# Attention weights kept in float32 with the nine taps innermost, up to the matmul that spreads them over the channels

## The chip, the cores and the metric

One Trainium2 chip, all 8 cores. The batch of 32 images is split into 4 images per core and the cores don't talk to each other. The metric is the device time of one launch in microseconds, that of the slowest core; lower is better. Within about 0.5% two kernels of this size can't be told apart.

## What is computed

The input is `x` (32, 56, 56, 96). Two residual blocks follow each other; `_gn` is a group norm with 32 groups of 3 channels.

```
x = x + _L0_conv_ref(_gn(x), W_v, W_a, b_a, W_o, b_o)     # outlook attention, 12 heads of 8, 3x3 windows, stride 2
x = x + _L1_conv_ref(_gn(x), w)                            # depthwise 3x3 convolution with the signs of w

# inside the first block
v = x @ W_v                                                # values, unfolded to 3x3 patches with stride 2
a = mean_pool_2x2(x) @ W_a + b_a                           # per 28x28 position and head a 9x9 matrix of logits
a = softmax(a * scale, axis=-1)                            # over the last nine
out = einsum('bnpqk,bnpkd->bnpqd', a, v_patches)           # n heads, p positions, q output tap, k input tap
y = fold(out)                                              # overlapping 3x3 outputs are added up
y @ W_o + b_o
```

## The kernel before

Channels lie on partitions, pixels along the free axis. Each core has four images; images 1, 2 and 3 are worked on whole, in two halves `h` of 14 window rows each, and the fourth (number 0, "shared") rides along: a third of its heads is added to each of the other three images as "riders" on 32 more lanes, so that 96 + 32 = 128 lanes are full. The names `(i, h)` mean image and half.

For each half the steps are: a 2x2 pool (`pa`, `pb`); nine matmuls `log` (L1203) that give the logits of one input tap `k` for 108 rows (9 output taps q x 12 heads) and 392 or 420 positions; `logr` (L612, L614), which copies them from PSUM into `att`, where the nine taps `k` are innermost; the softmax over them (`max` L1080, `sub` L583, `exp` L984, `sum` L1086, `inv` L1092, `mul` L590). Then the weights are multiplied by 4096 (`up` L989) and cut into two float16 parts, `high` (L621, L623: round to float16, written tap-major into `part0`) and `low` (L599: the rest, into `part1`). DMAs of the SP queue carry both parts into `stack[h]` (128 rows, float16), and a copy shifted by one position with them (L734, L739); the riders' rows come from a stash in HBM (`stash` L748, `xstack` L772).

The main work is a loop of 32 slots per half, 192 in all, with two terms each. For a slot, `bcast` (L1227) multiplies `stack` with a 0/1 matrix `sel` and so spreads the head rows over 128 lanes into a PSUM pair `bc`; `product` (L1105, VectorE) multiplies that by the window of the values; `pre` (L886, GpSimd) adds the two products in 125 of the slots; `add` and `addb` (L1244) put one or two of them through `W_o` and accumulate in `acc`. Where two window rows feed a pixel, a term takes two broadcast matmuls, one for each, and 432 are issued in all for 384 terms. `yadd` (L1115) and `xout` (L1001) take `acc` away.

Beside this run the loads and transposes of the next image (`in` L1177), the values (`V` L1211), the second block's taps on VectorE (L1134) and on ScalarE with GpSimd (L1022, L893), the transposes out (`out` L1185), and after the last slot a tail with matmuls for part of the convolution (L1264).

Every engine works through a list written out by hand (`SYNC`, `TENSOR`, `SCALAR`, `VECTOR`, `GPSIMD`). A step waits on semaphores for what it needs and holds up what stands behind it. `bcast` of a slot waits for the `product` two slots before it (two PSUM pairs); the first of a half waits for all DMAs into its `stack[h]`.

Of the kernel before, what the change touches and what calls it, by code (L numbers as in the profile page):

```python
# [59 lines left out]
PARTS = 2  # L60
VARIANTS = TAPS + 1
MAIN = PARTS * VARIANTS * HEADS
STACKED = MAIN + PARTS * VARIANTS * RIDERS
SELS = TAPS + 1
PART_UP = 4096.0
# [21 lines left out]
load:1.0 setup:0.1 load:1.6 load:2.0 load:2.3-5 load:2.2 load:2.6 load:2.1 stash:0.0.0-1 vstash:0.0 xstack:1.0.0-1  # L87
xval:1.0 stack:1.0.0 vstash:0.1 load:3.3 load:3.6 stack:1.0.1 xval:1.1 stash:0.1.0 xstore:1.0.0 load:3.1
xstack:1.1.0 load:3.0 stash:0.1.1 load:3.2 xstack:1.1.1 load:3.5 xstore:1.0.1 load:3.4 xstore:1.0.2 xstack:2.0.0
xval:2.0 xstack:2.0.1 stack:1.1.0 xstore:1.0.3 stack:1.1.1 load:4.6 load:4.0 load:4.3 xstore:1.1.0 load:4.1 load:4.5  # L90
load:4.4 stack:2.0.0 load:4.2 xstore:1.1.1 stack:2.0.1 xstore:1.1.2 xstack:2.1.0 xval:2.1 xstack:2.1.1 xstore:1.1.3
stack:2.1.0-1 xstore:2.0.0-1 store:1.0-2 xstore:2.0.2 xstack:3.0.0 xval:3.0 xstack:3.0.1 xstore:2.0.3 store:1.3
xstore:2.1.0 stack:3.0.0 xstore:2.1.1 store:1.4 stack:3.0.1 store:1.5 xstore:2.1.2 store:1.6 xstack:3.1.0 xval:3.1
xstack:3.1.1 xstore:2.1.3 stack:3.1.0 dload:4.0 xstore:3.0.0 stack:3.1.1 xstore:3.0.1-3 store:2.0 xstore:3.1.0
store:2.1 xstore:3.1.1 store:2.2 xstore:3.1.2 store:2.3-4 xstore:3.1.3 store:2.5-6 store:3.0-6 store:4.0-6
# [3 lines left out]
log:0.0.5 in:1.4 log:0.0.6 in:1.5 in:1.2 log:0.0.8 in:1.6 log:0.0.7 in:1.1 ga0:1 gb0:1 V:0.0.0-1 log:1.0.0-8  # L99
V:0.0.2-3 log:0.1.0-4 V:1.0.0-3 log:0.1.5-6 V:0.1.0-3 log:0.1.7-8 in:2.3 in:2.6 log:1.1.0-4 V:1.1.0-1 bcast:1.0-1  # L100
V:1.1.2-3 log:1.1.5-6 bcast:1.2 log:1.1.7 bcast:1.3 add:1.0 bcast:1.4 add:1.1 bcast:1.5 add:1.2 bcast:1.6 add:1.3
bcast:1.7 add:1.4 bcast:1.8 add:1.5 log:1.1.8 add:1.6 bcast:1.9 add:1.7 bcast:1.10 add:1.8 bcast:1.11 add:1.9
# [155 lines left out]
def steps_of(text):  # L258

    for token in text.split():  # L260
# [3 lines left out]
        for n in range(int(first), int(last or first) + 1):  # L264
            yield (kind, *(int(f) for f in front), n)


def build_program(nc, x, W_v, W_a, b_a, W_o, b_o, w_conv, ident, group, select, out, part_stash, value_stash,
# [4 lines left out]
    with ctx:  # L273
# [111 lines left out]
        for h in range(2):  # L385
            DONE["vstash", SHARED, h] = values_stashed[h], DMAS
            for p in range(PARTS):
                DONE["stash", SHARED, h, p] = stashed[h][p], TAPS * DMAS
# [964 lines left out]
```

## Time and profile before

| | |
|---|---|
| median of 3 runs | 559.07 us (558.99 to 561.13) |
| span of the profiled execution, slowest core (its own time is not listed apart from its span) | 560.3 us |
| spans of the eight cores | 554.7 to 560.3 us |
| TensorE busy | 449.5 us (80%), 1616 matmul records |
| VectorE busy | 477.8 us (85%) |
| ScalarE busy | 352.1 us (63%) |
| GpSimd busy | 397.6 us (71%) |

A float32 matmul of the program stands as two records in the trace (518 records for the 259 matmuls of `add` and `addb`); a float16 one stands as one. The busy time of a matmul row contains a modelled drain that overlaps the next matmul, so the distance between starts, not the duration, tells what a matmul costs the engine.

### The profile page before, as it was taken

The numbers are of one execution on the slowest core, as the hardware profiler recorded it, in microseconds if no ns is written. First come the engines' busy times: TensorE is split into PE (matmuls) and PEld (weight loads), VectorE is DVE, ScalarE is ACT, GpSimd is POOL, SyncE is SP. The second block draws the span as 40 slices with busy tenths as digits, with TensorE's granted clock in tenths as the row PEclk, the third lists the DMA queues.
The fourth block names the chain that finished last, engine by engine and source line by source line (L and its number), as shares of the span: only waits on it lengthen the run. The fifth ranks groups of instructions, "written<-read, shape, count | busy, mean of one in ns | idle before, by whom it ended". The sixth has DMA issues, their size and how long they took to land.

```text
span 560.3 us, 5958 instructions; the slowest of 8 cores (554.7 to 560.3 us)
## 1 busy us (share of the span) xinstructions
PE 449.5 (80%) x1616; PEld 236.9 (42%) x1616; DVE 477.8 (85%) x549; ACT 352.1 (63%) x483; POOL 397.6 (71%) x397
## 2 busy tenths in 40 slices
PE   5855496888856778896978998888977999989972
PEld 3632131334423324452434554444443555556461
DVE  4029999979838866999988999999999999997996
ACT  5597878724472875555687767763696443258774
POOL 5016757557909744879687899897878899981884
PEclk9886856579995877999998999999999999999985
DMA  6320251700453350115222222004412500110022
GB/s 145 79 85 0 74 141 40 181 25 0 78 98 50 70 120 5 37 40 141 39 39 64 69 53 53 13 5 105 105 33 63 128 7 15 32 32 26 13 84 78
DMA packets 24537, 34.52 MB, mean 62 GB/s; under 512 B 3624, under 2 KB 23024, under 8 KB 24368
## 3 DMA queue, kind: packets, MB, share of 16 engines
q1 hardware_dynamic: 24504, 34.14, 26.3%
q8 instruction: 13, 0.21, 0.2%
q14 instruction: 20, 0.16, 0.1%
HBM read 12.54 MB, written 10.29 MB: 41 GB/s over the span
## 4 chain that ended last, share of the span: by engine, by line
PE 32%; DVE 15%; POOL 13%; issue 11%; DMA 6%; ACT 4%; SPq 2%; DVEq 0%; ACTq 0%; POOLq 0%
PE acc L1244 14%; PE bc L1227 7%; DVE prod L1105 6%; POOL prod L886 5%; DMA part_stash<-part 4%; PE bc L1264 4%; PE side L1203 4%; POOL att L590 3%; POOL part L599 3%; DMA stack<-part 2%; DVE strip L1134 2%; ACT part L621 2%; POOL att L583 2%; DVE acc L1134 2%; PE side L1185 1%
## 5 line engine op out<-in xcount | busy, mean ns | idle before, releaser
L1244 PE MATMUL acc<-prod,wo 128*128 128x392 f32 x518 | 209.6, 507 | 14.4 <-POOL prod L886 8.0
L1105 DVE TENSOR_TENSOR prod<-bc,VAL 128x784 f32<-128x784 f32 x192 | 180.1, 961 | 11.7 <-PE bc L1227 10.0
L886 POOL TENSOR_TENSOR prod<-prod 128x392 f32<-128x392 f32 x125 | 130.8, 1058 | 25.4 <-DVE prod L1105 24.8
L1227 PE MATMUL bc<-stack,sel 128*128 128x392 f16 x432 | 108.8, 344 | 34.7 <-DVE prod L1105 27.4
L1244 PEld LDWEIGHTS acc<-prod,wo 128*128 128x128 f32 x518 | 93.8, 193 | 64.2 <-POOL prod L886 18.2
L893 POOL TENSOR_TENSOR X<-X,signed 96x448 f32<-96x448 f32 x80 | 92.7, 1161 | 13.8 <-ACT X L1014 7.7
L1227 PEld LDWEIGHTS bc<-stack,sel 128*128 128x128 f16 x432 | 39.7, 100 | 113.6 <-DVE prod L1105 49.3
L599 POOL TENSOR_TENSOR part<-att,part 108x504 f16<-108x504 f32 (+1 forms) x36 | 57.9, 1617 | 30.8 <-ACT part L621 17.1
L1022 ACT ACTIVATE signed<-XP,taps 96x448 f32<-96x448 f32 x72 | 47.2, 662 | 39.5 <-POOL X L893 39.0
L1203 PE MATMUL side<-pooled,wa 96*108 96x392 f32 (+1 forms) x108 | 57.3, 645 | 13.2 <-ACT VAL L621 6.1
L621 ACT ACTIVATE part<-att 108x1260 f16<-108x1260 f32 (+1 forms) x21 | 50.8, 2431 | 20.9 <-DVE att L590 13.6
L612 ACT ACTIVATE att<-side,ba 108x392 f32<-108x392 f32 (+1 forms) x50 | 47.0, 978 | 22.3 <-PE side L1203 21.8
L1080 DVE TENSOR_REDUCE top<-att 108x140 f32<-108x1260 f32 (+1 forms) x24 | 33.3, 1410 | 30.5 <-ACT att L612 30.5
L590 POOL TENSOR_TENSOR att<-att,top 108x504 f32<-108x504 f32 (+1 forms) x39 | 39.8, 1034 | 25.0 <-ACT top L989 24.9
L599 DVE TENSOR_TENSOR part<-att,part 108x252 f16<-108x252 f32 (+1 forms) x36 | 43.6, 1235 | 14.6 <-DMA part_stash<-part 9.2
L583 POOL TENSOR_TENSOR att<-att,top 108x504 f32<-108x504 f32 (+1 forms) x43 | 44.5, 1051 | 9.4 <-DVE top L1080 9.4
L1211 PE MATMUL side<-XN,wv 96*96 96x392 f32 (+1 forms) x64 | 37.3, 708 | 11.2 <-ACT XN L612 4.5
L1134 DVE SCALAR_TENSOR_TENSOR strip<-XP,taps,strip 96x448 f32<-96x448 f32 x63 | 42.7, 678 | 1.5 <-ACT strip L1007 1.2
L984 ACT ACTIVATE att<-att 108x1260 f32<-108x1260 f32 (+1 forms) x24 | 28.6, 1216 | 17.3 <-POOL att L583 9.8
L590 DVE TENSOR_TENSOR att<-att,top 108x504 f32<-108x504 f32 (+1 forms) x33 | 35.3, 1095 | 4.2 <-ACT top L989 4.1
L1203 PEld LDWEIGHTS side<-pooled,wa 96*108 96x108 f32 x108 | 21.0, 214 | 39.1 <-ACT att L612 15.8
L1086 DVE TENSOR_REDUCE top<-att 108x140 f32<-108x1260 f32 (+1 forms) x24 | 33.3, 1400 | 0.5 <-ACT att L984 0.5
(113 smaller groups left out, 582.2 us busy)
## 6 DMA issues: line engine op xcount, KB each, us to landing
tok_in<-in_x SPq DMA_DIRECT2D x35, 168.0 KB, 3.5
stack<-part SPq DMA_DIRECT2D x18, 275.3 KB
out<-tok_out SPq DMA_DIRECT2D x28, 168.0 KB, 2.1
stack<-part SPq DMA_DIRECT2D x18, 256.9 KB
part_stash<-part SPq DMA_DIRECT2D x6, 275.3 KB
stack<-part_stash SPq DMA_DIRECT2D x18, 91.8 KB
part_stash<-part SPq DMA_DIRECT2D x6, 256.9 KB
stack<-part_stash SPq DMA_DIRECT2D x18, 85.6 KB
```

Source lines behind the costliest of these rows:

```text
L583: ins.tensor_tensor(att[b][:, c, :], att[b][:, c, :], over_taps(top[b][:, c]), ALU.subtract).then_inc(done(engine, step), 1)
L590: ins.tensor_tensor(att[b][:, c, :], att[b][:, c, :], over_taps(top[b][:, c]), ALU.mult).then_inc(done(engine, step), 1)
L599: ins.tensor_tensor(low, a4(i, h)[:, :, r], high, ALU.subtract).then_inc(done(engine, step), 1)
L621: ins = nc.scalar.activation(to, source, ACT.Identity)
L886: nc.gpsimd.tensor_tensor(p[:, 0, :], p[:, 0, :], p[:, 1, :], ALU.add).then_inc(done("gpsimd", ("pre",)), 1)
L893: nc.gpsimd.tensor_tensor(y, y, signed[:, pool_taps.index((i, part, n)) % 2, :, :], ALU.add).then_inc(done("gpsimd", ("ptap",)), 1)
L1022: nc.scalar.activation(signed[:, m % 2, :, :], around(i, part, t), ACT.Identity, scale=sg[:, t:t + 1]).then_inc(done("scalar", ("signed",) ...
L1105: nc.vector.tensor_tensor(prod[:, slot_no(i, g) % PRODUCTS, :, :].rearrange("c a (i j) -> c a i j", j=WIN), b, v, ALU.mult).then_inc(done( ...
L1134: nc.vector.scalar_tensor_tensor(home(i)[:, rows_of_strip(part), :] if last else y, around(i, part, t), sg[:, t:t + 1], y, ALU.mult, ALU.a ...
L1203: nc.tensor.matmul(bank[0:QN, 0:ROWS[h] * WIN], wa[:, k, :, :], pooled[:, 0:ROWS[h], :], start=True, stop=True).then_inc(done("tensor", (" ...
L1227: last = nc.tensor.matmul(banks(i, g)[0:LANES, a, 0:UNIT], sel[:, which, :], stack[h][:, qi, ki * TAPS + kj, si:si + HALF, sj:sj + WIN], s ...
L1244: last = nc.tensor.matmul(acc[0:LANES, 0:UNIT], wo[:, :], prod[:, slot_no(i, g) % PRODUCTS, a, :], start=first, stop=s == LAST[c] and a == ...
```

## The change

The float16 parts go. `att` gets a zero column after each window row, and its float32 contents are what the DMAs copy, in one piece per row (3654 elements in a row). `stack[h]` becomes float32 with 128 rows in two groups of 64 and two blocks; the rows for output row taps 0 and 2 of the window are stacked in the two row groups at positions that match, so that a term with two window rows is one matmul too. The broadcast matmul reads float32 with a step of nine elements (36 bytes) from one position to the next. The steps `up`, `high` and `low` (24, 24 and 72) are gone; the lists `TENSOR` and all others are the same but for these, and `SYNC` has `stash`, `xstack` and `stack` once per half in place of twice. `logr` of a half now waits for the DMAs of the half two before it, which read the same `att`.

```diff
-        att = [sb(f"att{b}", [QN, ROWS[0] * WIN, KK]) for b in range(2)]
+        att = [sb(f"att{b}", [QN, ROWS[0], GRID, KK]) for b in range(2)]
...
-        sel = sb("sel", [STACKED, SELS, LANES], F16)
+        sel = sb("sel", [2 * GROUP_ROWS, 3 * VARIANTS, LANES])
...
-        parts = [sb(f"part{p}", [QN, KK, ROWS[0], GRID], F16) for p in range(PARTS)]
-        stack_n = TAPS * KK * (HALF + 1) * GRID
-        stack_flat = [sb(f"stack{h}", [STACKED, stack_n + stack_n % 2], F16) for h in range(2)]
+        stack = [sb(f"stack{h}", [2 * GROUP_ROWS, 2, BLOCK]) for h in range(2)]
...
-        def second_part(eng, ins, engine, step):
-            _, i, h, k = step
-
-            after(eng, ("high", i, h, k // THIRDS), moved(*half_before(i, h), 1))
-            r = rows_of(h, k)
-            low, high = (parts[p][:, :, r, 0:WIN] for p in (1, 0))
-            ins.tensor_tensor(low, a4(i, h)[:, :, r], high, ALU.subtract).then_inc(done(engine, step), 1)
...
-            after(eng, *each("low", *half_before(i, h, 2), n=NINTHS))
+            after(eng, moved(*half_before(i, h, 2)))
...
-                after(sp, *(each("low", i, h, n=NINTHS) if p else each("high", i, h, n=THIRDS)),
-                      ("bcast", own_before(i), (h + 1) * SLOTS - 1))
...
+                after(sp, *each("mul", i, h, n=NINTHS), ("bcast", own_before(i), (h + 1) * SLOTS - 1))
+                for qi, (group, block, at) in PLACE.items():
+                    r0, nr = piece_rows(h, qi)
+                    r0, n, row = r0 * PIECE_ROW, nr * PIECE_ROW, group * GROUP_ROWS
+                    sp.dma_start(stack[h][row:row + PN, block, at:at + n],
+                                 flat(i, h, slice(qi * PN, (qi + 1) * PN))[:, r0:r0 + n],
+                                 ).then_inc(stacked[h], DMAS)
...
-                    for n, ((si, qi, ki), (sj, qj, kj), which) in enumerate(who):
-                        last = nc.tensor.matmul(
-                            banks(i, g)[0:LANES, a, 0:UNIT], sel[:, which, :],
-                            stack[h][:, qi, ki * TAPS + kj, si:si + HALF, sj:sj + WIN],
-                            start=(n == 0), stop=(n == len(who) - 1))
+                    (_, qi, ki), (sj, _, kj), which = who[0]
+                    group, block, at = PLACE[qi]
+                    heads = sel[:, (2 if len(who) == 2 else group) * VARIANTS + which, :]
+                    at += ki * TAPS + kj
+                    pieces = stack[h][:, block, at:at + (HALF - 1) * PIECE_ROW + (sj + WIN - 1) * KK + 1]
+                    pieces = bass.AP(pieces.tensor, pieces.offset + sj * KK,
+                                     [pieces.ap[0], [PIECE_ROW, HALF], [KK, WIN]])
+                    last = nc.tensor.matmul(banks(i, g)[0:LANES, a, 0:UNIT], heads, pieces, start=True, stop=True)
```

TensorE's list at the first slots of image 1, half 0, before (`bc` is the broadcast, `acc` the matmul through `W_o`, `side` the logits and values):

```order
L1227 MATMUL bc<-stack,sel 128x392 x2
L1244 MATMUL acc<-prod,wo 128x392
L1227 MATMUL bc<-stack,sel 128x392 x4
L1244 MATMUL acc<-prod,wo 128x392
L1227 MATMUL bc<-stack,sel 128x392 x4
L1244 MATMUL acc<-prod,wo 128x392
L1227 MATMUL bc<-stack,sel 128x392 x3
L1244 MATMUL acc<-prod,wo 128x392
```

and the same place in the changed kernel:

```order
L1205 MATMUL bc<-stack,sel 128x392 x2
L1219 MATMUL acc<-prod,wo 128x392
L1205 MATMUL bc<-stack,sel 128x392 x2
L1219 MATMUL acc<-prod,wo 128x392
L1205 MATMUL bc<-stack,sel 128x392 x2
L1219 MATMUL acc<-prod,wo 128x392
L1205 MATMUL bc<-stack,sel 128x392 x2
L1219 MATMUL acc<-prod,wo 128x392
```

Nothing moves; the slots with three or four broadcasts have two, which are now float32. On the SP queue, this stood between the riders' rows of image 2, half 0, and the rest of image 1, half 1 (`stack<-part_stash` are riders, `stack<-part` the image's own rows):

```order
L772 DMA stack<-part_stash 4x11745 x3
L772 DMA stack<-part_stash 4x9x434
L778 DMA VAL<-value_stash 32x1829
L772 DMA stack<-part_stash 4x11745 x3
L772 DMA stack<-part_stash 4x9x434
L734 DMA stack<-part 36x9x406
L739 DMA stack<-part 12x3x405
```

and this now:

```order
L755 DMA VAL<-value_stash 32x1829
L749 DMA stack<-part_stash 4x3654 x3
L749 DMA stack<-part_stash 4x3645
L749 DMA stack<-part_stash 4x3654 x3
L749 DMA stack<-part_stash 4x3645
L749 DMA stack<-part_stash 4x3654 x3
L749 DMA stack<-part_stash 4x3645
L763 DMA sum_stash<-XN 32x392
L713 DMA stack<-att 36x3393
L716 DMA stack<-att 12x3384
```

The riders of a half take 12 DMAs in place of 8, its own rows 6 in place of 12.

## Rows read from the trace of the kernel before

**Rows 1.** The page: span, busy time and share of each engine.
```profile
span 560.3 us, 5958 instructions; the slowest of 8 cores (554.7 to 560.3 us)
PE 449.5 (80%) x1616; PEld 236.9 (42%) x1616; DVE 477.8 (85%) x549; ACT 352.1 (63%) x483; POOL 397.6 (71%) x397
```

**Rows 2.** Busy time in windows: PE, PEld, DVE, ACT, POOL, granted clock, DMA.
```profile
440.00:460.00 20.00, 19.93 (x76) 10.52 (x75) 19.99 (x29) 7.48 (x12) 19.86 (x20) 1.00 0.23 52
460.00:480.00 20.00, 20.00 (x85) 11.38 (x84) 19.89 (x28) 8.20 (x13) 19.86 (x20) 1.00 0.06 15
120.00:500.00 380.00, 324.95 (x1201) 169.20 (x1201) 346.29 (x385) 223.83 (x294) 306.38 (x295) 0.96 0.25 54
```

**Rows 3.** TensorE's timeline from 320 us: start, duration, records.
```profile
320.20 0.56 PE L1185 MATMUL side<-idn,X 96*112 96x96 f32 x4
320.61 0.51 PE L1227 MATMUL bc<-stack,sel 128*128 128x392 f16 x2
320.95 1.48 PE L1244 MATMUL acc<-prod,wo 128*128 128x392 f32 x4
322.27 0.51 PE L1227 MATMUL bc<-stack,sel 128*128 128x392 f16 x2
```

**Rows 4.** Groups by shape on PE, 111 to 500 us: busy, mean ns, idle before.
```profile
L1244 PE MATMUL acc<-prod,wo 128*128 128x392 f32 x516 | 208.7, 507 | 14.4 <-POOL prod L886 8.0 <-DVE X L1115 3.7 <-ACT XN L1001 1.8
L1227 PE MATMUL bc<-stack,sel 128*128 128x392 f16 x432 | 108.8, 344 | 34.7 <-DVE prod L1105 27.4 <-issue 7.0
L1203 PE MATMUL side<-pooled,wa 96*108 96x392 f32 x44 | 19.7, 538 | 1.7 <-ACT att L612 1.7
L1203 PE MATMUL side<-pooled,wa 96*108 96x420 f32 x36 | 17.7, 601 | 4.2 <-ACT att L612 3.7 <-ACT pooled L612 0.6
L1211 PE MATMUL side<-XN,wv 96*96 96x392 f32 x24 | 11.4, 576 | 1.4 <-ACT spill L954 1.4
L1177 PE MATMUL side<-idn,tok_in 112*96 112x112 f32 x76 | 10.1, 259 | 0.0
L1211 PE MATMUL side<-XN,wv 96*96 96x448 f32 x12 | 7.0, 690 | 0.9 <-ACT X L943 0.9
L1185 PE MATMUL side<-idn,X 96*112 96x96 f32 x44 | 6.2, 263 | 0.0
L1272 PE MATMUL side<-att,wo 96*96 96x392 f32 x14 | 5.8, 492 | 0.0
```

**Rows 5.** Groups by shape, whole span: ScalarE and GpSimd with and without a step of nine.
```profile
L621 ACT ACTIVATE part<-att 108x1260 f16<-108x1260 f32 x18 | 44.8, 2495 | 16.8 <-DVE att L590 13.6 <-POOL att L590 3.2
L984 ACT ACTIVATE att<-att 108x1260 f32<-108x1260 f32 x20 | 24.6, 1251 | 17.3 <-POOL att L583 9.8 <-DVE att L583 7.4
L599 POOL TENSOR_TENSOR part<-att,part 108x504 f16<-108x504 f32 x28 | 50.1, 1796 | 30.5 <-ACT part L621 16.8 <-DMA part_stash<-part 13.8
L583 POOL TENSOR_TENSOR att<-att,top 108x504 f32<-108x504 f32 x28 | 33.4, 1204 | 9.4 <-DVE top L1080 9.4
```

**Rows 6.** The page's group of VectorE's removed steps, over all shapes.
```profile
L599 DVE TENSOR_TENSOR part<-att,part 108x252 f16<-108x252 f32 (+1 forms) x36 | 43.6, 1235 | 14.6 <-DMA part_stash<-part 9.2
```

**Rows 7.** TensorE's timeline where the first slot starts, 100 to 116 us.
```profile
100.97 7.19 PE L1203 MATMUL side<-pooled,wa 96*108 96x392 f32 x10 [0.69 <-ACT X L935]
114.19 1.46 PE L1227 MATMUL bc<-stack,sel 128*128 128x392 f16 x4 [3.22 <-issue]
```

**Rows 8.** TensorE's timeline between the halves of image 1, 183 to 213 us.
```profile
183.43 0.51 PE L1227 MATMUL bc<-stack,sel 128*128 128x392 f16 x2
...
212.32 0.81 PE L1227 MATMUL bc<-stack,sel 128*128 128x392 f16 x2 [3.81 <-issue]
```

**Rows 9.** The SP queue's issues there: start, duration of issue.
```profile
184.02 1.65 SPq L772 DMA_DIRECT2D stack<-part_stash  x4
...
206.46 0.78 SPq L739 DMA_DIRECT2D stack<-part  x1
```

**Rows 10.** TensorE's timeline where the last slot ends, 497 to 502.5 us.
```profile
501.31 1.49 PE L1282 MATMUL bc<-wa,idn 96*96 96x196 f32 x8
```

More of the change, by code:

```diff
@@ L711, in rimmed @@
                                         ALU.add).then_inc(done(engine, step), 1)
-        shared = {"pa": pool_columns, "pb": pool_rows, "sub": less_max, "mul": times_inverse, "low": second_part}
-        either = {"sum1": sum_half, "rim": rimmed, "pnorm": pool_norm, "normed": normed, "logr": logits, "Vr": values,
-                  "high": first_part}
+        shared = {"pa": pool_columns, "pb": pool_rows, "sub": less_max, "mul": times_inverse}
+        either = {"sum1": sum_half, "rim": rimmed, "pnorm": pool_norm, "normed": normed, "logr": logits, "Vr": values}
         block = ctx.enter_context(nc.Block())
@@ L745, in stash @@
-            def stash(i, h, p):
-                after(sp, *(each("low", i, h, n=NINTHS) if p else each("high", i, h, n=THIRDS)))
-                for q in range(TAPS):
-                    sp.dma_start(part_stash[h, p][:, q, :, 0:ROWS[h], :],
-                                 parts[p][q * PN:(q + 1) * PN, :, 0:ROWS[h], :]).then_inc(stashed[h][p], DMAS)
+                after(sp, *each("mul", i, h, n=NINTHS), ("bcast", own_before(i), (h + 1) * SLOTS - 1))
[5 more added lines that the diff above has]
+                                 ).then_inc(stacked[h], DMAS)
+                    sp.dma_start(stack[h][row + PN:row + PN + HEADS, block, at + TAPS - 1:at + TAPS - 1 + n - KK],
+                                 flat(i, h, slice(qi * PN, qi * PN + HEADS))[:, r0 + KK:r0 + n],
+                                 ).then_inc(stacked[h], DMAS)
@@ L780, in store_riders @@
             def store_riders(i, h, c):
-                after(sp, ("xout", i, h, c), *(each("low", i, 1, n=NINTHS) if i == TAIL - 1 else ()))
+                after(sp, ("xout", i, h, c), *([("stack", i, 1)] if i == TAIL - 1 else ()))
                 rows = slice(RIDERS * DIM * (i - 1), RIDERS * DIM * i)
@@ L905, in rim_of_tail @@
             def rim_of_tail(i, _):
-                after(pool, *each("low", TAIL - 1, 0, n=NINTHS))
+                after(pool, ("stack", TAIL - 1, 0))
                 then(nc.gpsimd.memset(tail_p[:, 0:PAD_P:PAD_P - 1, :], 0.0))
@@ L1216, in broadcast @@
                 if s == 0:
[L1218 removed]
+                    after(pe, ("stack", i, h), ("xstack", i, h))
                     if i == 1:
```

452 lines of the change are left out of this document (213 added, 239 removed).

## The prediction, made before the changed kernel ran

> **What bounds the kernel now.** I read the page first, for the share of each engine [rows 1]. VectorE (85%) and TensorE (80%) are close together, so neither row settles the question, and a mean over stages hides it. The busy time in windows says more: from 460 to 480 us TensorE, VectorE and GpSimd are all busy for 19.9 us or more of 20, at a granted clock of 1.00 [rows 2]. There nothing is left to take up more work on any of the three.
>
> Next I priced TensorE's work by the distance between starts, since durations overlap. In the timeline four `acc` records start at 320.95 and the next group at 322.27: 1.32 us, or 0.33 us for a float32 record of 392 columns. Two float16 `bc` records take 0.34 us, from 320.61 to 320.95: 0.17 us each. Four transposes of a strided `X` take 0.41 us, from 320.20 to 320.61, about 0.10 us each [rows 3]. Scaled by columns these price the whole stage from the first slot (114.2 us [rows 7]) to the last (501.3 us, where the matmuls that only keep the clock up begin [rows 10]), with the counts of [rows 4]:
>
> acc 516 x 0.33 = 170; bc 432 x 0.17 = 73; logits 44 x 0.33 + 36 x 0.354 = 27; values 24 x 0.33 + 12 x 0.377 = 12; tail sums 14 x 0.33 = 5; transposes 120 x 0.10 = 12. Together 300 us.
>
> The stage lasts 387 us, so TensorE has 87 us of slack in it, and that is all a change may add to TensorE before it sets the end by itself. Some 15 us of it lie between the halves of image 1: 28.9 us pass between two broadcasts [rows 8], with about 14 us of work in them.
>
> **What the change adds.** Every term is now one float32 matmul, 384 of them, and one such matmul is two records. If a `bc` record costs what an `acc` record of the same shape costs, that is 768 x 0.33 = 253 us in place of 73: TensorE's work in the stage goes from 300 to 480 us. The 48 second matmuls that are saved are in this sum.
>
> The unknown is whether TensorE can read its moving operand with a step of 36 bytes at that pace. No moving operand of the trace does it. Two rows stand on either side. Against a cost: the transposes out load 112 columns of `X` at a step of four elements (16 bytes), each in 0.10 us, or 0.92 ns per element [rows 3]; the new read needs 392 elements in 0.33 us, 0.84 ns each, if it fetches an element once per record. By this row a record costs between 0.33 and 0.36 us, the upper value adding 23 us in all. For a cost: ScalarE takes 2495 ns for 1260 elements where it reads at a step of nine, and 1251 ns where it reads them side by side, a factor of 2.0; GpSimd takes 1796 against 1204 ns, a factor of 1.5, though both strided rows also write float16 [rows 5]. At these factors the 253 us become 506 or 380. I take 0.33 us, because the row of TensorE's own port is nearer than those of other engines, and keep both factors for the rivals.
>
> The Trainium skill speaks against this change here: "SBUF — State Buffer", in its note on cachelines, says that lines are 16 bytes long, that full bandwidth wants at least two hits on a line, and that float32 can be strided for free by no more than four elements. Nine elements are beyond that. The trace row at a step of four is the border of this rule and can't refute it; by the rule the result is the second rival below.
>
> **What the change removes.** `low` costs VectorE 43.6 us [rows 6] and GpSimd 50.1 us in its larger form, `high` ScalarE 18 x 2.495 = 45 us and a little more in other shapes [rows 5]. All of it lies beside TensorE's 480 us, so in the stage it is worth only the stalls that it caused there. VectorE is busy for 346 of 380 us of the stage now [rows 2]; with about 30 us less and some 510 us of time it falls to 62%. So of the 72 us of TensorE's idle time outside the gap of image 1 most is filled. I keep a quarter, 18 us, for the places where a list still stands in wrong order.
>
> The gap of image 1 stays in part. The last `mul` of half (1, 1) stands in VectorE's list behind the last product of half (1, 0), and ahead of `stack:1.1` on the SP queue stand the 12 rider DMAs of image 2. From the last product on: 0.96 us for it, 12 x 0.41 = 4.9 us of issue, 6 x 0.78 = 4.7 us, and 5.9 us from the last issue's start to the broadcast as before (206.46 to 212.32) [rows 8, 9]: 16.5 us, against 12 to 13 us of sums, logits and values for TensorE, of which some wait too, since `logr` of (2, 1) now waits for the same DMAs. I take 8 us of idle time and 3 us for the half clock that follows such a pause: the two `bc` records at 212.32 show 0.81 us [rows 8] in place of 0.51 [rows 3].
>
> Before the first slot the parts of halves (0, 0) and (1, 0) go, two of the eight halves: about 11 of VectorE's 43.6 us [rows 6], of which I take half to be on the path. But `logr` of (1, 1) now waits for the rows of (1, 0) to land, and behind it stand three logits and two values ahead of the first broadcast. The ten logit records there took 7.19 us at half clock [rows 7]. I count 3 us gained, between -2 and 8.
>
> **Sum.** First slot at 111, work 480, idle 18 + 8 + 3 = 29, and 560.3 - 501.3 = 59 us of unchanged tail: 679 us. The profiled span of 560.3 us is 1.2 us above the median of the runs, so I say 678 us, 21% slower. With 5 us of idle time and the first slot at 106 it is 649; with 60 us of idle time 709.
>
> **The rivals.**
> - A mild cost of the step. At 0.36 us per record 701 us; up to 0.45 us per record 768 x 0.12 = 92 us more, 770. The weight row speaks for no more than the first.
> - The step costs a factor of 1.5 to 2. The broadcasts take 126 to 253 us more, and the idle time shrinks to some 15 us: 790 to 917 us. For it speak ScalarE's and GpSimd's rows [rows 5], against it TensorE's own row at 16 bytes [rows 3]. This is where the skill's rule on lines leads.
> - The chip doesn't hold the full clock when all cores run float32 without pause. Against it: 1.00 from 460 to 480 us, with TensorE busy without a gap [rows 2]. Each tenth of the work that is done at the half clock, as after the pause at 212 us, costs 48 us; with two tenths it is 774. The Trainium skill, "TensorE: Matmul & The Clock Gate", Part 1, names a peak-current limit at 13/16 of the clock once three cores of a die run dense matmuls, which as an estimate would be 480 x 3/13 = 111 us more, 789; the trace doesn't agree in that window.
> - The other side: the stalls set the time, not TensorE. The mechanism is the wait for `stack` in the gap and behind `low`; its price is what of the 87 us of slack is left. It decides only if the added work is under 87 us, a `bc` record under 0.21 us. Were it 0.17 us and a matmul one record, the work would fall by 8 us and perhaps 20 us of stalls would go: 531 us. Against it stands that all `acc` matmuls of the same shape and type are two records at 0.33 us.
>
> That the change isn't what it says can be excluded: the order shows two plain `bc` matmuls in each slot.
>
> **Chances.** The forecast (no cost of the step, 649 to 709 us) 0.73; mild cost 0.09; factor of 1.5 to 2 0.12; clock 0.04; other side 0.02. The range goes from 645 to 790 us, the price at GpSimd's factor: it holds nearly all of the first two and of the clock's case, and leaves out the rest, under 2 in 10. About 0.5% is what a measurement of this kernel can tell from no change: faster by more than that 0.015, within it 0.01, slower 0.975.
>
> **What would show it.** The group of `bc` on TensorE has 768 records, and four in a row start 1.31 to 1.33 us apart at a granted clock of 1.00; 2.0 or 2.6 us would prove the step's cost. TensorE is busy for over 90% of the stage, VectorE and GpSimd fall to about 60%, no `low` or `high` is there, and the waits of `bc` for `product` outside the gap nearly vanish. The stage from the first broadcast to the last `acc` takes about 509 us. The forecast is wrong if the four take longer, if the granted clock falls below 1.00 in dense stretches, or if more than 60 us of idle time are left because lists that fitted the old pace block each other at the new one.

## The result, and the profile after

The changed kernel takes **981.02 us** (980.23 to 984.33, 4 runs) against 559.03 us (558.08 to 561.13, 4 runs): a ratio of **1.754, 95% interval 1.749 to 1.760**. The prediction said 678 us, with a range of 645 to 790. The side was right, and the size far off: 303 us were missing. Times are medians of all runs, and the ratios leave out the few runs in which the cores of one die showed a lower clock and took longer.

The page of the slowest core, to be read beside [rows 1], with the costliest groups after it (busy us, mean ns of one, idle time before):

```profile
span 978.9 us, 6377 instructions; the slowest of 8 cores (971.9 to 978.9 us)
PE 886.6 (91%) x1952; PEld 359.8 (37%) x1952; DVE 429.9 (44%) x510; ACT 298.3 (30%) x438; POOL 332.5 (34%) x361
...
PE 83%; DMA 5%; DVE 4%; SPq 4%; ACT 2%; issue 1%; POOL 0%; ACTq 0%; POOLq 0%
...
L1205 PE MATMUL bc<-stack,sel 128*128 128x392 f32 x768 | 565.4, 872 | 0.0
L1077 DVE TENSOR_TENSOR prod<-bc,VAL 128x784 f32<-128x784 f32 x192 | 186.6, 973 | 440.0 <-PE bc L1205 387.4
```

TensorE is the bound: 91% busy, 83% of the chain, and its broadcasts are never kept waiting (0.0 us of idle time before 768 records). VectorE spends 387 us waiting for them. The count is the forecast's. The price is not, as the timeline of TensorE from 401 us shows, the place that answers to [rows 3]:

```profile
401.87 2.94 PE L1205 MATMUL bc<-stack,sel 128*128 128x392 f32 x4
404.64 0.84 PE L1219 MATMUL acc<-prod,wo 128*128 128x392 f32 x2
```

Four broadcast records take 404.64 - 401.87 = 2.77 us, 0.69 us each; I had said 0.33, and that 2.6 us would prove the step's cost. 768 x 0.6925 = 532 us, 279 more than the 253 forecast. A low clock has no part in it, as the busy time in windows shows (PE, PEld, DVE, ACT, POOL, granted clock, DMA), here and over the whole stage from the first slot to the last work:

```profile
400.00:500.00 100.00, 100.00 (x196) 37.49 (x196) 37.61 (x46) 31.56 (x47) 30.80 (x35) 1.00 0.14 33
122.65:916.92 794.27, 771.81 (x1558) 294.25 (x1557) 316.80 (x366) 186.22 (x266) 258.19 (x269) 0.98 0.12 28
```

TensorE is busy for 100 of 100 us, at a granted clock of 1.00, and the mean over the stage is 0.98. The trace has another view of this where the first slot starts, in the first eight records:

```profile
122.65 5.76 PE L1205 MATMUL bc<-stack,sel 128*128 128x392 f32 x8
128.23 1.50 PE L1183 MATMUL side<-XN,wv 96*96 96x392 f32 x4
```

The clock in two windows within them:

```profile
122.90:124.30 1.40, 1.40 (x3) 0.65 (x3) 1.40 (x2) 0.50 (x1) 0.00 (x0) 0.50 0.00 0
126.00:128.20 2.20, 2.20 (x4) 0.60 (x3) 0.73 (x1) 0.00 (x0) 1.83 (x2) 1.00 0.00 0
```

The eight take (128.23 - 122.65) / 8 = 0.70 us each, though the granted clock rises from 0.50 to 1.00 under way. A record that takes as long at 2.4 as at 1.2 GHz is not limited by the array at 2.4. The `bc` records of before were: a group of two lasted 0.81 us at half clock against 0.51 [rows 3, 8]. At the half clock the array alone takes nearly as long: in the kernel with float32 broadcasts of step one and the old parts (below), the first eight take 0.67 us each at 0.50, from 114.87 to 120.23 us. There the step costs almost nothing.

The idle time of TensorE has three large pieces, which the timeline of PE shows with what ended each:

```profile
115.67 4.39 PE L1175 MATMUL side<-pooled,wa 96*108 96x392 f32 x6 [19.76 <-ACT att L593]
...
275.73 1.64 PE L1175 MATMUL side<-pooled,wa 96*108 96x392 f32 x2 [8.56 <-ACT att L593]
...
650.67 1.68 PE L1219 MATMUL acc<-prod,wo 128*128 128x392 f32 x2 [9.73 <-POOL prod L863]
```

The first and the third are waits for the DMAs of the restack, one step further back, on ScalarE and on GpSimd:

```profile
114.67 1.66 ACT L593 ACTIVATE att<-side,ba 108x392 f32<-108x392 f32 x2 [20.39 <-DMA stack<-att]
...
649.20 0.19 POOL L885 MEMSET att<- 96x116 f32 x1 [18.63 <-DMA stack<-att]
```

`att` is now read by the DMAs themselves, so whoever writes the next weights (`logr`, the `edge` fills) waits until the rows have landed. The first slot starts at 122.65, the last work of the stage ends at 916.92. With the terms of the forecast the span is 122.65 + work (227 + 532 = 759) + 35 + tail 62 = 979. The 35 us, which the forecast calls idle, are what is left when all work is counted at the full clock: the window above has 22.5 us in which TensorE is idle (794.27 - 771.81), and most of the rest should be work at the half clock, which the trace shows after the pauses.

### The profile page after: what moved, and what is told of

Read it like the earlier page. It is cut to its first block, busy times and chain, and to the rows that moved or that the text cites. A ratio compares the mean times of both kernels' runs of the same rounds, so it can differ in the third digit from the quotient of the medians.

```text
span 978.9 us, 6377 instructions; the slowest of 8 cores (971.9 to 978.9 us)
## 1 busy us (share of the span) xinstructions
PE 886.6 (91%) x1952; PEld 359.8 (37%) x1952; DVE 429.9 (44%) x510; ACT 298.3 (30%) x438; POOL 332.5 (34%) x361
## 4 chain that ended last, share of the span: by engine, by line
PE 83%; DMA 5%; DVE 4%; SPq 4%; ACT 2%; issue 1%; POOL 0%; ACTq 0%; POOLq 0%
PE bc L1205 54%; PE acc L1219 17%; PE side L1175 3%; DMA stack<-att 3%; SPq L713 2%; PE bc L1239 2%; PE side L1183 2%; PE bc L1257 2%; PE side L1149 1%; DMA part_stash<-att 1%; ACT att L593 1%; DVE strip L1106 1%; SPq L716 1%; DVE acc L1106 1%; PE bc L1175 1%
## 5 line engine op out<-in xcount | busy, mean ns | idle before, releaser
L1205 PE MATMUL bc<-stack,sel 128*128 128x392 f32 x768 | 565.4, 872 | 0.0
L1077 DVE TENSOR_TENSOR prod<-bc,VAL 128x784 f32<-128x784 f32 x192 | 186.6, 973 | 440.0 <-PE bc L1205 387.4
L1205 PEld LDWEIGHTS bc<-stack,sel 128*128 128x128 f32 x768 | 153.2, 201 | 240.5 <-issue 195.9
L1219 PEld LDWEIGHTS acc<-prod,wo 128*128 128x128 f32 x518 | 102.4, 201 | 183.0 <-issue 136.1
L1175 PE MATMUL side<-pooled,wa 96*108 96x392 f32 (+1 forms) x108 | 52.7, 598 | 41.9 <-ACT att L593 39.6
L973 ACT ACTIVATE XN<-acc 32x392 f32<-32x392 f32 x24 | 11.8, 490 | 205.9 <-PE acc L1219 205.6
L580 POOL TENSOR_TENSOR att<-att,top 108x504 f32<-108x504 f32 (+1 forms) x39 | 35.6, 928 | 56.1 <-DVE top L1064 56.1
L574 POOL TENSOR_TENSOR att<-att,top 108x504 f32<-108x504 f32 (+1 forms) x43 | 40.8, 966 | 30.3 <-DVE top L1052 30.3
L912 ACT ACTIVATE X<-side 96x448 f32<-96x448 f32 x21 | 20.3, 986 | 52.8 <-PE side L1149 52.5
L1003 ACT ACTIVATE tok_out<-side 112x384 f32<-112x384 f32 x28 | 13.5, 483 | 55.6 <-PE side L1157 55.4
L1149 PE MATMUL side<-idn,tok_in 112*96 112x112 f32 x140 | 22.4, 297 | 8.4 <-DMA tok_in<-in_x 5.8
```

Of the source, the lines that this page charges most:

```text
L574: ins.tensor_tensor(a, a, over_taps(t), ALU.subtract).then_inc(done(engine, step), 1)
L580: ins.tensor_tensor(a, a, over_taps(t), ALU.mult).then_inc(done(engine, step), 1)
L1077: nc.vector.tensor_tensor(prod[:, slot_no(i, g) % PRODUCTS, :, :].rearrange("c a (i j) -> c a i j", j=WIN), b, v, ALU.mult).then_inc(done( ...
L1175: nc.tensor.matmul(bank[0:QN, 0:ROWS[h] * WIN], wa[:, k, :, :], pooled[:, 0:ROWS[h], :], start=True, stop=True).then_inc(done("tensor", (" ...
L1205: last = nc.tensor.matmul(banks(i, g)[0:LANES, a, 0:UNIT], heads, pieces, start=True, stop=True)
L1219: last = nc.tensor.matmul(acc[0:LANES, 0:UNIT], wo[:, :], prod[:, slot_no(i, g) % PRODUCTS, a, :], start=first, stop=s == LAST[c] and a == ...
```

## Experiments

What was in doubt: is it the **step** of the moving operand that doubles the record, or that it is float32, or the new layout? If the step, is the price one per element beyond some step, or one per 16-byte line of SBUF that is opened? And what were the removed work and the new waits worth by themselves?

### The step back to one element

```diff
-    pieces = bass.AP(pieces.tensor, pieces.offset + sj * KK, [pieces.ap[0], [PIECE_ROW, HALF], [KK, WIN]])
+    pieces = bass.AP(pieces.tensor, pieces.offset + sj, [pieces.ap[0], [PIECE_ROW, HALF], [1, WIN]])
```

> The changed kernel with one edit: the broadcast matmul reads its moving operand with a step of one element (rows still 261 elements apart), so it reads other numbers and the output is not the attention's; counts, types, waits and DMAs are the same. Theory A (the step costs): a bc record falls from 0.69 to 0.33 us, the stage's work from 759 to 480 us, and the kernel lands at the forecast sum plus the 12 us that the first slot came late, 680 to 700 us. Theory B (a float32 moving operand laid out in short rows over this stack is slow for another reason than the step): records stay at 0.69 us and the kernel at 981 us.

Measured: **717.68 us** (716.57 to 718.98), ratio 1.281 (1.276 to 1.285). The step alone is worth 263 us of the 303. In the trace of this kernel TensorE's timeline and the broadcasts' group read:

```profile
300.56 1.51 PE L1205 MATMUL bc<-stack,sel 128*128 128x392 f32 x4
301.91 1.48 PE L1219 MATMUL acc<-prod,wo 128*128 128x392 f32 x4
...
L1205 PE MATMUL bc<-stack,sel 128*128 128x392 f32 x768 | 294.0, 505 | 0.0
```

(301.91 - 300.56) / 4 = 0.34 us for a broadcast, as for an `acc` record beside it (0.33). Everything else of the change is in this kernel, and it is 40 us above the forecast; most of them come from waits, which are seen below, and 768 x 0.01 = 8 us from the record at 0.34 us in place of 0.33.

### The step swept, in float32

Each half of an image reads with another step: 2, 3, 4, 5, 7 and 8 elements.

```diff
+STEPS = {(1, 0): 2, (1, 1): 3, (2, 0): 4, (2, 1): 5, (3, 0): 7, (3, 1): 8}
...
+    step = STEPS[i, h]
+    pieces = bass.AP(pieces.tensor, pieces.offset + sj * step, [pieces.ap[0], [PIECE_ROW, HALF], [step, WIN]])
```

> The changed kernel, in which the broadcast matmul of each half reads with a step of its own: image 1 half 0 step 2, half 1 step 3; image 2 steps 4 and 5; image 3 steps 7 and 8 elements of float32. It reads other numbers, so the output is not the attention's. Theory A1 (the cost is that of 16-byte lines, free with two elements on a line): step 2 costs 0.33 us per record, step 3 something between, 4, 5, 7 and 8 all 0.69 us. Theory A2 (any step other than one costs the full price): all six 0.69 us. Theory A3 (the cost grows with the step, or with a clash of banks at even steps): 4 and 8 differ from 5 and 7.

Measured: 923.29 us, with a pace of its own in each half. One group of four and its successor for the steps 2, 3, 4 and 8, from TensorE's timeline of this kernel, all at a granted clock of 1.00:

```profile
161.06 1.59 PE L1207 MATMUL bc<-stack,sel 128*128 128x392 f32 x4
162.49 0.82 PE L1221 MATMUL acc<-prod,wo 128*128 128x392 f32 x2
...
280.67 2.27 PE L1207 MATMUL bc<-stack,sel 128*128 128x392 f32 x4
282.77 0.83 PE L1221 MATMUL acc<-prod,wo 128*128 128x392 f32 x2
...
390.95 2.93 PE L1207 MATMUL bc<-stack,sel 128*128 128x392 f32 x4
393.70 0.84 PE L1221 MATMUL acc<-prod,wo 128*128 128x392 f32 x2
...
799.77 2.97 PE L1207 MATMUL bc<-stack,sel 128*128 128x392 f32 x4
802.56 0.84 PE L1221 MATMUL acc<-prod,wo 128*128 128x392 f32 x2
```

Quarter of each distance: **0.36, 0.53, 0.69 and 0.70 us**; at 5 and 7 elements it is 0.69 and 0.70 too. So the price rises in proportion to the step from 8 bytes on and stops at 16.

### The step swept, in float16

The kernel before, its float16 broadcasts read with steps of 1, 2, 4, 5, 8 and 9 elements of 2 bytes.

```diff
+STEPS = {(1, 0): 1, (1, 1): 2, (2, 0): 4, (2, 1): 5, (3, 0): 8, (3, 1): 9}
...
+    flat = stack_flat[h][:, at:at + 1]
+    moving = bass.AP(flat.tensor, flat.offset, [flat.ap[0], [261, HALF], [STEPS[i, h], WIN]])
...
-    banks(i, g)[0:LANES, a, 0:UNIT], sel[:, which, :],
-    stack[h][:, qi, ki * TAPS + kj, si:si + HALF, sj:sj + WIN],
+    banks(i, g)[0:LANES, a, 0:UNIT], sel[:, which, :], moving,
```

> The kernel before, in which the float16 broadcast matmul of each half reads rows 261 elements apart with a step of its own: image 1 half 0 step 1, half 1 step 2; image 2 steps 4 and 5; image 3 steps 8 and 9 elements of float16. It reads other numbers, so the output is not the attention's. Theory A1 (lines of 16 bytes, and an element fetched once costs 1.77 ns when it has a line of its own): step 1 at 0.17 us per record, steps 8 and 9 at 0.69 us. Theory C (a float32 record fetches each element twice, 0.88 ns a fetch): steps 8 and 9 at 0.35 us. Theory D (float16 is never slowed by a step): 0.17 us in all halves.

Measured: 646.79 us. From TensorE's timeline of this kernel, the steps of 2, 5 and 8 elements:

```profile
231.53 0.55 PE L1231 MATMUL bc<-stack,sel 128*128 128x392 f16 x2
231.91 0.82 PE L1247 MATMUL acc<-prod,wo 128*128 128x392 f32 x2
...
373.05 1.04 PE L1231 MATMUL bc<-stack,sel 128*128 128x392 f16 x2
373.91 0.84 PE L1247 MATMUL acc<-prod,wo 128*128 128x392 f32 x2
...
449.68 1.54 PE L1231 MATMUL bc<-stack,sel 128*128 128x392 f16 x2
451.04 0.84 PE L1247 MATMUL acc<-prod,wo 128*128 128x392 f32 x2
```

Halves of these: 0.19, 0.43 and 0.68 us. All prices side by side, in us per record of 392 columns at full clock:

| step in bytes | 2 | 4 | 8 | 10 | 12 | 16 | 18 | 20 | 32 | 36 |
|---|---|---|---|---|---|---|---|---|---|---|
| 16-byte lines per element | 0.13 | 0.25 | 0.50 | 0.63 | 0.75 | 1 | 1 | 1 | 1 | 1 |
| float16, one record a matmul | 0.18 | 0.19 | 0.35 | 0.43 | | 0.68 | 0.70 | | | |
| float32, two records a matmul | | 0.34 | 0.36 | | 0.53 | 0.69 | | 0.69 | 0.70 | 0.69 |
| 0.69 x lines | 0.09 | 0.17 | 0.35 | 0.43 | 0.52 | 0.69 | 0.69 | 0.69 | 0.69 | 0.69 |

One rule fits both types: **at the full clock a record takes the longer of its pace in the array (0.17 or 0.33 us) and 0.69 us / 392 = 1.76 ns for each 16-byte line that it opens.** The measured times lie within 0.03 us of it. It depends on bytes, not on elements, and a float32 element opens its line once per record: opened twice, it would pay twice what float16 pays at 16 bytes, and both pay 0.69. The pace in the array is that of the full clock; at the half clock it is 0.67 us for float32, as above. The Trainium skill, "SBUF — State Buffer", in its note on cachelines, states 16-byte lines with two hits needed for full bandwidth; two elements per line are indeed read at 0.36 us, almost the pace of neighbours. The four float32 elements that it calls free are not what these runs show: three cost 0.53 and four 0.69 us, the full price.

### The step on the weights' side

The kernel with a step of one, its stationary operand read at steps of 1, 2, 3, 4, 8 and 9 elements.

```diff
+WSTEPS = {(1, 0): 1, (1, 1): 2, (2, 0): 3, (2, 1): 4, (3, 0): 8, (3, 1): 9}
...
+    heads = bass.AP(flat.tensor, flat.offset + which, [flat.ap[0], [WSTEPS[i, h], LANES]])
```

> The changed kernel with a step of one on the moving operand, in which the weights of the broadcast are read with a step of 1, 2 (image 1), 3, 4 (image 2), 8 and 9 (image 3) float32 elements, other numbers, so not the attention's output. Theory G (the weight load has the same pace of one line in 1.77 ns, 128 x 1.77 = 227 ns, and is hidden behind the matmul before it): loads of 190 to 230 ns at steps of 4 and up and records still 0.34 us apart. Rival H (the weight port fetches a line in 0.92 ns or less, as I took the transposes to say): loads as long as at step one.

Measured: 715.47 us in the profiled execution. The groups of weight loads at a step of 1 (123 to 200 us) and of 8 (520 to 590 us), mean ns of one after the comma:

```profile
L1208 PEld LDWEIGHTS bc<-stack,sel 128*128 128x128 f32 x124 | 23.1, 189 | 17.0 <-issue 7.2
L1208 PEld LDWEIGHTS bc<-stack,sel 128*128 128x128 f32 x121 | 37.7, 315 | 6.0 <-DVE prod L1078 0.4 <-issue 0.2
```

At the six steps a load of 128 columns takes 189, 195, 252, 309, 315 and 314 ns, each in a stretch at a granted clock of 1.00, but the records behind it stay at 0.34 us, since it is done while the previous one runs. Neither theory has these sizes: the first said 190 to 230 ns from a step of 4 on, the rival no rise at all. These rows stand for the steps of 2 (250 to 300 us), 3 (320 to 390 us) and 4 (410 to 460 us):

```profile
L1208 PEld LDWEIGHTS bc<-stack,sel 128*128 128x128 f32 x84 | 16.1, 195 | 11.1 <-DVE prod L1078 0.4
L1208 PEld LDWEIGHTS bc<-stack,sel 128*128 128x128 f32 x109 | 27.2, 252 | 10.1 <-issue 0.2
L1208 PEld LDWEIGHTS bc<-stack,sel 128*128 128x128 f32 x79 | 24.4, 309 | 4.3 <-issue 0.2
```

With these steps a load opens 64, 96 and 128 lines, and 32 more lines cost 57 ns each time: 1.78 ns per line, the price found for the moving operand. The theory's price of a line was right, then, and its sum lacked what stands beside it, about 80 ns (309 - 128 x 1.78 = 81; an estimate from these rows, not measured by itself).

What, then, was the row of 0.92 ns worth? Here are the loads of the transposes in the trace of before, by shape (mean ns after the comma):

```profile
L1177 PEld LDWEIGHTS side<-idn,tok_in 112*96 112x96 f32 x140 | 17.2, 145 | 18.6 <-issue 8.4 <-ACT X L935 3.1 <-ACT XP L935 2.7
L1185 PEld LDWEIGHTS side<-idn,X 96*112 96x112 f32 x112 | 16.3, 197 | 16.3 <-issue 11.0 <-ACT tok_out L1031 2.8
```

And the four loads that belong to the transposes of [rows 3], with their successor, at a granted clock of 1.00:

```profile
320.04 0.57 PEld L1185 LDWEIGHTS side<-idn,X 96*112 96x112 f32 x4
320.50 0.21 PEld L1227 LDWEIGHTS bc<-stack,sel 128*128 128x128 f16 x2
```

The four start within 0.46 us, 1.03 ns per element (elsewhere up to 1.4), near the 0.92 that I took from the matmuls behind them. By its own duration a load of `X` lasts 197 ns, 1.76 ns for each of 112 elements; but a load of `tok_in`, which has no step, lasts 145 ns for 96, or 1.51 ns. And both are shorter per element than the 309 ns of 128 columns above. So a record of 392 columns would be anything from 0.40 us (1.03 ns) to 0.69 us (1.76 ns) by this row, according to how it is read: it is the row of one kind of weight load, and gives no price for a moving operand.

### Is it per partition?

The changed kernel, its broadcasts over 64 rows of the stack in halves 0 and 32 rows in halves 1.

```diff
+    rows = slice(0, 64 if h == 0 else 32)
+    pieces = bass.AP(pieces.tensor, pieces.offset, [[pieces.ap[0][0], rows.stop], *pieces.ap[1:]])
+    heads = heads[rows]
```

> The changed kernel with a step of nine, in which the broadcast matmul reads only the first 64 rows of stack and sel in half 0 of each image and the first 32 rows in half 1 (part of the sum over rows is left out). If the pace is that of each partition's own lines, records stay at 0.69 us in both halves. If the partitions share a way to TensorE, records are faster with 64 rows, and with 32 again.

Measured: 1245.95 us, which neither view expected. In TensorE's timeline, where the granted clock is 1.00 from start to end:

```profile
682.97 3.02 PE L1208 MATMUL bc<-stack,sel 32*128 32x392 f32 x4
...
880.57 3.02 PE L1208 MATMUL bc<-stack,sel 64*128 64x392 f32 x4
```

The next records start 2.96 us later in both cases: 0.74 us each with 32 and with 64 rows, against 0.69 with 128. Fewer rows make a record no faster, so the limit isn't one that the partitions share. At a granted clock of 0.50 it is hardly slower, 0.765 us:

```profile
524.55 3.13 PE L1208 MATMUL bc<-stack,sel 64*128 64x392 f32 x4
527.61 1.68 PE L1222 MATMUL acc<-prod,wo 128*128 128x392 f32 x2
```

Of the 265 us that this kernel is longer, some 40 to 60 are these records' (768 x 0.05 to 0.075). The rest is the clock's, under which all other matmuls run slower. The windows of this kernel:

```profile
380.00:400.00 20.00, 20.00 (x28) 6.52 (x27) 3.90 (x4) 0.94 (x2) 3.03 (x3) 0.59 0.03 9
400.00:420.00 20.00, 20.00 (x33) 7.69 (x32) 5.79 (x6) 2.42 (x5) 5.03 (x5) 0.55 0.07 20
```

TensorE is busy for 20 of 20 us at a granted clock of 0.55 to 0.59 (mean of the cores 0.61; 0.94 with 128 rows). To part the step from the rows, the same cut was made at a step of one:

> The changed kernel with a step of one element (4 bytes) between neighbours, and its broadcasts contract over 64 rows in the halves 0 and over 32 rows in the halves 1 in place of 128 (the other rows of the stack are left out). With the step of nine the same cut to 64 and 32 rows took 1245.95 us at a mean granted clock of 0.61, where 128 rows had 0.94. Theory W (fewer rows alone pull the granted clock down): the mean clock is under 0.75 here too and the time over 800 us. Theory S (the fall needs the slow strided read and few rows together): the mean clock is 0.90 or more and the time 705 to 730 us, as with 128 rows (717.68).

Measured: 941.09 us in the profiled execution. In it the clock of cores 0 to 3 stood at 0.81 from about 170 to 235 us; cores 4 to 7, without such a stretch, took 917 to 930 us at a mean clock of 0.76 to 0.77 (708 to 714 us and 0.91 to 0.92 with 128 rows). That is theory W, the time above 800 us and the clock just above the 0.75 that it named. Fewer rows alone bring the clock down, and fewer rows with the slow read bring it lower still, to 0.61, though the slow read with 128 rows doesn't (0.94). The records of this kernel at a granted clock of 1.00:

```profile
443.18 1.62 PE L1208 MATMUL bc<-stack,sel 64*128 64x392 f32 x4
444.73 1.58 PE L1222 MATMUL acc<-prod,wo 128*128 128x392 f32 x4
```

They take 0.39 us each, against 0.34 with 128 rows. The 0.05 us that a record with fewer rows takes longer are there with and without the step; what they are isn't shown.

### What the removed work was worth

First at the old pace of the broadcasts. The changed kernel, reading the upper half of each float32 as float16 with a step of 4 bytes: 384 records, no `low`, no `high`.

```diff
+    halves = stack[h][:, :, :].rearrange("r b n -> r (b n)").bitcast(F16)
+    at = 2 * (block * BLOCK + at + sj) + 1
+    pieces = halves[:, at:at + 1]
+    pieces = bass.AP(pieces.tensor, pieces.offset, [pieces.ap[0], [2 * PIECE_ROW, HALF], [2, WIN]])
+    heads = sel[:, :, :].rearrange("r w n -> r (w n)").bitcast(F16)
+    heads = heads[:, which * LANES:(which + 1) * LANES]
```

> The changed kernel, in which the broadcast matmul reads the upper 16 bits of each stacked number as float16 at a step of 4 bytes, with float16 weights: one record of about 0.195 us per term, other numbers, so not the attention's output. TensorE's work is that of the kernel before (302 against 300 us in the stage), and everything else is the changed kernel. It shows what the removal of high, low and up and the new waits are worth under the old pace. Theory F (the removed 100 us on VectorE and GpSimd were beside the path, and the new waits cost what they cost the changed kernel): 555 to 580 us. Rival (the removed work was on the path): 510 to 540 us.

Measured: **573.69 us**, ratio 1.020 (1.015 to 1.026). With the broadcasts nearly as cheap as before, the change still loses. In the page of this kernel VectorE and GpSimd have lost their work:

```profile
PE 447.2 (78%) x1568; PEld 240.4 (42%) x1568; DVE 433.3 (76%) x510; ACT 298.4 (52%) x438; POOL 333.2 (58%) x361
...
PE 46%; DVE 15%; DMA 11%; SPq 10%; issue 8%; ACT 5%; POOL 4%; DVEq 0%; ACTq 0%; POOLq 0%
```

45 us of VectorE and 64 of GpSimd are gone against [rows 1], and DMAs and their issue (SPq) now make up 21% of the chain, where the page of before has 8%.

Then the other way round: the kernel before with its parts kept, and one float32 matmul of step one per term.

```diff
-    for n, ((si, qi, ki), (sj, qj, kj), which) in enumerate(who):
-        last = nc.tensor.matmul(
...
+    (si, qi, ki), (sj, qj, kj), which = who[0]
+    at = (qi * KK + ki * TAPS + kj) * 64 + si * GRID + sj
+    flat = stack_flat[h][:, :].bitcast(F32)[:, at:at + 1]
+    moving = bass.AP(flat.tensor, flat.offset, [flat.ap[0], [261, HALF], [1, WIN]])
+    heads = sel[:, :, :].rearrange("r w n -> r (w n)").bitcast(F32)[:, which * 32:which * 32 + LANES]
+    last = nc.tensor.matmul(banks(i, g)[0:LANES, a, 0:UNIT], heads, moving, start=True, stop=True)
```

> The kernel before with one edit: each term's broadcast is one float32 matmul with a step of one, read from the same stack bits taken as float32 (other numbers, so not the attention's output). The parts, all their work and their DMAs stay. It is the added TensorE work without the removed work. Theory F: TensorE is the bound by itself, its stage work is 488 us, and the parts are hidden: 680 to 710 us, as little or less than the changed kernel at step one (717.7), since the first slot is not 12 us late. Rival (the parts still cost stalls): 730 us or more.

Measured: **689.11 us**, ratio 1.229 (1.223 to 1.235). This is the first theory. The kernel has all of the work of `low` and `high`, and is 29 us faster than the changed kernel at the same step.

### The two waits taken out

In three kernels `stack:1.0` goes ahead of the value stash and two loads on the SP queue, and GpSimd's `edge:4.0` behind `norm1:2`.

```diff
-vstash:0.1 load:3.3 load:3.6 stack:1.0 xval:1.1 ...
+stack:1.0 vstash:0.1 load:3.3 load:3.6 xval:1.1 ...
...
-ptap:1.4.6-7 mul:3.0.6 pre:2.50 pre:2.52-55 edge:4.0 pre:2.56-57 ...
+ptap:1.4.6-7 mul:3.0.6 pre:2.50 pre:2.52-55 pre:2.56-57 ...
...
-norm1:2 pre:3.6-11 ...
+norm1:2 edge:4.0 pre:3.6-11 ...
```

With a step of one element:

> The changed kernel read with a step of one (other numbers, so not the attention's output), and two steps moved in the written lists: stack:1.0 on the SP queue goes ahead of vstash:0.1 and two loads, and edge:4.0 on GpSimd, which waits for the DMAs of half (3, 0), goes behind norm1:2. Theory E (two places of head-of-line blocking hold the step-one kernel above the forecast: TensorE idle for 20.9 us before the first slot, 13.9 us behind edge:4.0): the first gets 6 to 7 us shorter and the second goes, 717.7 falls to 695 to 703 us. Rival: the DMAs take as long wherever they stand and the next wait takes the place, 712 us or more.

With the step of nine, the full computation:

> The changed kernel itself, step of nine and full computation, with the two list edits of step1_order (stack:1.0 earlier on the SP queue, edge:4.0 later on GpSimd). Theory E: these stalls are in front of TensorE and not hidden behind the strided reads, so the same 15 to 25 us go: 956 to 966 us. Rival: with TensorE this slow the stalls are covered, 975 us or more.

With the float16 view:

> The broadcasts read the upper 16 bits of each float32 weight as float16 (a step of 4 bytes, one record per term, 384 in all; the lower bits are left out), and the two list edits are made: the rows of half (1, 0) are issued ahead of the value stash and two loads on the SP queue, and GpSimd's edge:4.0 comes behind norm1:2. Without the list edits this form took 573.69 us against 561.72 before: the broadcasts keep the old pace, the work of low and high is gone, and two new waits are there. Theory F (the removed work is worth little at the old pace too, and the two waits take more than it gives): the edits give back 18 to 25 us, as they did with the step of one, so 549 to 556 us, ratio 0.975 to 0.99. Rival (the stalls behind products, not these waits, set this form's time): within 5 us of 573.69, 568 to 576 us. Second rival (the removed work was worth its 40 to 50 us on VectorE once the waits are gone): under 540 us.

| form | as it was | with the edits | ratio to before, 95% |
|---|---|---|---|
| step of one | 717.68 | 693.06 | 1.237 (1.232 to 1.243) |
| step of nine | 981.02 | 963.29 | 1.717 (1.711 to 1.723) |
| float16 view | 573.69 | 556.7 | 0.995 (0.992 to 0.999) |

The edits give 25, 18 and 17 us between the medians, and about 25, 21 and 14 us by the ratios, which set each form against the kernel before as it ran beside it. For the last I expected 549 to 556, a little too much; it ends 4 us under the kernel before, at the border of what can be told from no change. TensorE's timeline of the step of one with the edits, where the first slot starts and where the last ends:

```profile
107.57 4.39 PE L1175 MATMUL side<-pooled,wa 96*108 96x392 f32 x6 [11.35 <-ACT att L593]
111.75 3.01 PE L1183 MATMUL side<-XN,wv 96*96 96x448 f32 x4
114.55 1.80 PE L1205 MATMUL bc<-stack,sel 128*128 128x392 f32 x4
...
631.34 1.82 PE L1257 MATMUL bc<-wa,idn 96*96 96x196 f32 x10
```

Its first slot comes at 114.55 us, where without the edits it came at 123.37; the stage then lasts 517 us in place of 528, and the tail of this core 59 in place of 65.

The same kind of edit in the kernel before, for both halves of image 1:

> The kernel before with the same kind of edit: stack:1.0.1 goes ahead of vstash:0.1 and two loads on the SP queue, and stack:1.1.1 ahead of xstore:1.0.3. Theory: the first slot comes 3 us and the second half of image 1 2 us earlier, and a part of it stays, 555 to 558 us against 560. Rival: another wait takes the place, no difference.

Measured: 561.06 us against 560.45, ratio 0.999 (0.997 to 1.002), which is the rival. The first slot did come 3 us earlier, at 111.34 in place of 114.19 [rows 7], but the last work of the stage ends at 500.92 in place of 501.31. So other waits take these 3 us back within the stage. Which ones isn't shown; `logr` is not among those that wait for these DMAs directly, as it is in the changed kernel. No complete kernel of this study beats the one before.

## Why the prediction was wrong

**The step that failed** is "I take 0.33 us, because the row of TensorE's own port is nearer than those of other engines". The record costs 0.69 us at a step of nine and 0.34 at a step of one: 279 of the 300 us between the forecast's sum and the span. Two things were wrong in it. The row was one of weight loads, and what they take says nothing of the moving operand: the four loads start 1.03 ns per element apart, where the moving operand needs 1.76 ns, and the loads without a step, which would have shown how little of such a row is the step, were not looked at. Nor is the weights' side free: 128 columns go from 189 to 309 ns at the same 16 bytes, behind the records. And I called the step of 16 bytes "the border of this rule", which "can't refute it"; with 16-byte lines a step of four is already one line per element, the same as nine. The border lies at two.

**The rival that came true** is "the step costs a factor of 1.5 to 2", at 0.12; ScalarE's factor of 2.0 [rows 5] was close (0.6925 / 0.33 = 2.1), which no run shows to be more than luck: TensorE's factor is the price of a line over the pace of its array, 2.1 for float32 and 4 for float16 (0.69 against 0.17 us). Its 917 us still fell 64 short: 768 x (0.6925 - 0.66) is 25, the time left beside the work was 35 us where I let it shrink to 15, the first slot came 12 us late and the tail was 3 us longer. The last 4 us lie between span and time: the forecast took 1.2 us off the span, and the time came out 2.1 us above it.

**The smaller miss** is "first slot at 111". I counted a gain for the removed parts and named the wait that stood against it, `logr` of (1, 1) behind the rows of (1, 0), but gave it no price. It cost 20 us of idle time, the first of the three pieces above, and put the slot at 122.65. The edit on the SP queue takes 6 us of this back at the step of nine. The third piece, 10 us at 650 us, is of the same kind on GpSimd, and I had not seen it at all: `edge:4.0` stood in a list whose order was made when no engine waited for these rows.

**What held.** 768 records, TensorE busy for 97% of the stage, no waits of `bc` for products, the clock of 1.00 in dense stretches, a tail of 62 against 59 us. For the rest of TensorE's work the forecast had 227 us at the full clock; the window has 240 us beside the broadcasts (771.8 - 532), with some of it at the half clock. What is left beside the work was 35 us for 29. With the step at one and the two waits out, span 690.4 us = first slot 114.55 + 488 of work + 29 left + 59 of tail; the forecast's sum was 111 + 480 + 29 + 59. So the rest of the sum stands, and the price of one record was what it lacked. That the two 29 agree is partly luck: the forecast had 26 us idle and 3 for the half clock, started from "72 us of TensorE's idle time" outside the gap, while the trace of before has only 55 us of idle time in the whole stage (387.1 us, 332.05 busy). The mean clock of 0.95 there accounts for at most some 19 of the other 32 of the 87 us, and the rest stays open. In the kernel with the step of one and the edits, 18 of the 29 us are idle (516.79 us, 498.96 busy). VectorE fell to 44% in place of 60%, only because the stage is longer (at a step of one it is at 60%); GpSimd's 47% there is below the 60% that I said.

**The removed work** was said to be "worth only the stalls that it caused". Measured: at the new pace nothing (689.11 with it, 693.06 without it and with the waits mended), at the old one about 4 us (556.7 against 560.9; 0.6 to 4.7 us by the interval). Some 110 us of work on VectorE and GpSimd, at 85% and 71%, and 54 us on ScalarE were nearly free, and the waits that came with the change (14 to 17 us in that form) cost three to four times as much.

## What to carry to other kernels

Price a strided operand of TensorE in 16-byte lines: count the lines that a record opens, multiply by the 1.76 ns found here, and take that or the array's pace, whichever is longer; two elements per line are nearly as good as neighbours for float32 (0.36 against 0.34 us), and so are four bytes of step for float16 (0.19 against 0.18). A price must be that of the operation in question: the loads of the transposes, at 16 bytes too, said nothing of the moving operand. A row with a step needs one beside it of the same operation without. And where a change drops a copy, ask who now waits for the source: here ScalarE and GpSimd came to wait for DMAs that neither had waited for at these places, and moving two entries of the lists was worth some 14 to 25 us, more than the work that was saved.

## What the runs showed of the hardware

- The read of the moving operand goes at 1.76 ns per 16-byte line, the same for float16 and float32, and no faster with 32 rows than with 128. At a step of nine it doesn't follow the clock: 0.70 us a record while the granted clock rises from 0.50 to 1.00, and with 64 rows 0.765 us at 0.50 and 0.74 at 1.00.
- At a step of 16 bytes or more a float16 record costs as much as a float32 one (0.68 and 0.69 us). A float32 matmul is two records, so there it costs twice a float16 one; without a step it costs four times as much (2 x 0.34 against 0.17 us).
- Weight loads pay for the step too (189 to 315 ns for 128 columns of float32; 1.78 ns for each line more between 64 and 128 lines), out of sight while a record of 0.34 us covers them.
- With operands of 64 and 32 rows the mean granted clock fell from 0.91 to 0.76 at a step of one and from 0.94 to 0.61 at a step of nine, also where TensorE had no gap (0.55 to 0.59 over stretches of 20 us at a step of nine); with 128 rows it was 1.00 in such stretches. Why isn't settled by these two runs.
- A record with 64 or 32 rows takes 0.05 us longer than one with 128 at a granted clock of 1.00, with and without the step (0.74 for 0.69, 0.39 for 0.34).
